# Four places for the differences, and a wait on the clip four blocks back, in the last stage of a graph kernel

**Profile.** One profiled execution on the slowest core, in us unless ns is written; L12 is line 12 of the kernel. 1 busy time (PEld: TensorE's weight loads), 2 busy tenths in 40 slices (PEclk: granted clock), 3 DMA queues, 4 the chain that ended last, 5 costly groups with the idle time before them and its releaser, 6 DMA issues.

```text
span 3263.8 us, 50020 instructions
## 1 busy us (share of the span) xinstructions
PE 2283.3 (70%) x12152; PEld 1856.9 (57%) x12152; DVE 1656.8 (51%) x6519; ACT 810.5 (25%) x2165; POOL 2495.1 (76%) x2066
## 2 busy tenths in 40 slices
PE   6777766777776666565564876776777677664998
PEld 5655555555554555555553876766767677661333
DVE  6676666666666444444442433333333333323998
ACT  3454444444442000000000000000000000002999
POOL 7777777777777888888888877778877878786443
PEclk8677777687776555555555877777777777776999
DMA  7777776776775555555554545545454554544897
GB/s 211 205 217 210 205 205 203 207 216 205 204 204 170 89 90 87 88 88 88 89 90 82 132 102 105 109 107 111 97 106 99 108 109 100 107 75 116 292 296 254
DMA packets 410483, 479.41 MB, mean 147 GB/s; under 512 B 164354, under 2 KB 253058, under 8 KB 410434
## 3 DMA queue, kind: packets, MB, share of 16 engines
q1 hardware_dynamic: 216946, 311.68, 32.8%
q0 software_dynamic: 150144, 64.19, 19.5%
q10 hardware_dynamic: 43344, 103.04, 8.3%
HBM read 298.26 MB, written 180.40 MB: 147 GB/s over the span
## 4 chain that ended last, share of the span: by engine, by line
POOL 55%; issue 20%; PE 9%; DMA 8%; DVE 5%; ACT 1%; SPq 0%; DVEq 0%; ACTq 0%; POOLq 0%
POOL early L438 19%; POOL ax L445 18%; POOL axe L445 11%; POOL hd L454 7%; DMA axe<-sums,addi_a 4%; DMA ax<-sums,addi_b 3%; PE pD L1039 1%; PE pQ L962 1%; DVE late L883 1%; PE pQ L1059 1%; PE pX L1061 1%; PE pX L1062 1%; PE pQ L1061 1%; PE pX L1059 1%; PE pQ L1062 1%
## 5 line engine op out<-in xcount | busy, mean ns | idle before, releaser
L438 POOL DMA_INDIRECT early<-in_x,gidx x782 | 759.3, 971 | 238.7 <-issue 237.1
L445 POOL DMA_INDIRECT ax<-sums,addi_b x391 | 616.4, 1577 | 132.9 <-issue 115.5
L445 POOL DMA_INDIRECT axe<-sums,addi_a x391 | 610.4, 1561 | 119.7 <-issue 107.3
L1039 PE MATMUL pD<-vals,early 128*128 128x64 f32 x1960 | 331.9, 344 | 311.6 <-ACT sums L591 311.2
L591 ACT ACTIVATE sums<-pD 128x256 f32<-128x256 f32 x196 | 75.1, 383 | 1862.1 <-DMA ax<-sums,addi_b 1116.4
L1039 PEld LDWEIGHTS pD<-vals,early 128*128 128x128 f32 x1960 | 318.4, 256 | 331.6 <-issue 331.6
L1017 PE MATMUL pB<-ident,middle 128*64 128x128 f32 x3136 | 463.3, 319 | 30.3 <-DMA middle<-axe 30.3
L454 POOL DMA_INDIRECT hd<-hsc,sput x391 | 381.9, 977 | 120.0 <-issue 114.9
L1017 PEld LDWEIGHTS pB<-ident,middle 128*64 128x64 f32 x3136 | 439.9, 166 | 39.4 <-issue 30.5
L852 DVE SCALAR_TENSOR_TENSOR early<-srow,scolf,pQ 128x128 f32<-128x128 int32 (+3 forms) x392 | 197.8, 541 | 506.1 <-PE pD L1039 506.1
L1039 PE MATMUL pD<-vals,late 128*128 128x64 f32 x784 | 190.2, 424 | 276.9 <-ACT sums L591 275.1
(11 more groups left out here) (119 smaller groups left out, 3285.8 us busy)
## 6 DMA issues: line engine op xcount, KB each, us to landing
srow<-in_src_row SPq DMA_DIRECT2D x294, 256.0 KB, 4.0
middle<-axe SPq DMA_DIRECT2D x392, 128.0 KB
axe<-zero ACTq DMA_DIRECT2D x96, 512.0 KB
late<-in_xt SPq DMA_DIRECT2D x98, 256.0 KB, 5.9
hd<-late SPq DMA_DIRECT2D x98, 256.0 KB, 2.1
ax<-zero ACTq DMA_DIRECT2D x98, 256.0 KB
keep<-nf_row SPq DMA_DIRECT2D x196, 128.0 KB, 3.2
late<-hd SPq DMA_DIRECT2D x98, 256.0 KB, 3.1
```

What stands on the lines that cost most here:

```text
L438: nc.gpsimd.indirect_dma_start(rows[:, r, g % G, half_row:half_row + D], None, x, at(gidx[:, b * 2 * G + g:b * 2 * G + g + 1])).then_inc(p ...
L445: nc.gpsimd.indirect_dma_start(table_, at(addi[ph][:, col:col + 1]), sums[:, b % 2, g, :], None, compute_op=ALU.add).then_inc(into, 16)
L1039: ins = nc.tensor.matmul(half(pD, q)[:, i * D:(i + 1) * D], lhs, vals[:, q, j * D:(j + 1) * D], start=(j == i), stop=(j == js[-1]))
```

**Timings so far.**

| | before |
|---|---|
| time, median of 3 runs | 3264.91 us (3264.84 to 3266.68) |
| profiled execution, its own time | 3265.53 us |
| its span | 3263.8 us |
| PE busy | 2283.3 us (70%) |
| DVE busy | 1656.8 us (51%) |
| ACT busy | 810.5 us (25%) |
| POOL busy | 2495.1 us (76%) |
| differences of the last stage, L485 POOL | x98, 124.0 us busy, mean 1266 ns |
| idle time of POOL before them | 140.6 us, of it 74.7 us ended by the load of `ax2` |

**Task.**

```python
x = _layernorm(x + _L0_gnn_ref(...), axis=-1)      # the table hd in the kernel
...
def _L1_gnn_ref(x, alpha_train, vals, rows, cols):
    alph = jnp.clip(jax.nn.sigmoid(alpha_train), 1e-07, 1.0 - 1e-07)
    ax = _spmm(vals, rows, cols, x, n)
    ax = alph * _spmm(vals, rows, cols, ax, n)     # the table ax2 in the kernel
    f = ax - x
    f = jnp.nan_to_num(f, nan=0.0, posinf=100000.0, neginf=-100000.0)
    return jnp.clip(f, -10.0, 10.0)
x = _layernorm(x + _L1_gnn_ref(...), axis=-1)
```

**Modification.** The buffer `fv` gets four places instead of two, GpSimd writes place `b % 4` and waits for the clips of block b - 4 instead of b - 2, and the clips read that place. The arena that holds the buffers of this stage grows from 10,000 to 10,600 words per partition.

```diff
-        carve, again = arena("late", 10000)
+        carve, again = arena("late", 10600)
...
         fh, fa, fo = (carve(P, RING, CH * D) for _ in range(3))
-        fv, fpos, fneg = (carve(P, 2, CH * D) for _ in range(3))
+        fv, fpos, fneg = carve(P, RING, CH * D), carve(P, 2, CH * D), carve(P, 2, CH * D)
...
             def difference(b, r, k):
                 pool.wait_ge(f_in[r], 32 * (k + 1))
-                after(pool, f_clip, done(b - 2))
-                nc.gpsimd.tensor_tensor(fv[:, r % 2, :], fa[:, r, :], fh[:, r, :], ALU.subtract).then_inc(f_diff, 1)
+                after(pool, f_clip, done(b - RING))
+                nc.gpsimd.tensor_tensor(fv[:, r, :], fa[:, r, :], fh[:, r, :], ALU.subtract).then_inc(f_diff, 1)
...
-                v.tensor_scalar(fpos[:, q, :], fv[:, q, :], 0.0, 10.0, ALU.max, ALU.min)
-                v.tensor_scalar(fneg[:, q, :], fv[:, q, :], 0.0, -10.0, ALU.min, ALU.max).then_inc(f_clip, 1)
+                v.tensor_scalar(fpos[:, q, :], fv[:, r, :], 0.0, 10.0, ALU.max, ALU.min)
+                v.tensor_scalar(fneg[:, q, :], fv[:, r, :], 0.0, -10.0, ALU.min, ALU.max).then_inc(f_clip, 1)
```

**After the run.** Change in run time: +0.95%.

| | before | after |
|---|---|---|
| time, median | 3264.91 us (5 runs, 3262.68 to 3268.64) | 3295.82 us (5 runs, 3294.92 to 3298.28) |
| ratio to before | | 1.0095, 95% interval 1.0082 to 1.0109 |
| profiled execution | 3265.53 us | 3295.04 us |
| its span | 3263.8 us | 3293.3 us |
| differences L485, busy | 124.0 us | 126.0 us |

The change made the kernel 30.9 us slower, 0.95%. The last stage starts at nearly the same moment (first difference at 2987.9 us before, 2986.8 us after), so the time is lost inside it: from its first difference to the end of the span it takes 275.9 us before and 306.5 us after.

What follows compares the result with a forecast made beforehand. The prediction took the last stage as bound by nearly full VectorE (29.21 of 30 us), with TensorE and ScalarE also nearly full: nothing removed, 23 collisions at about 0.9 us added, 3264.9 + 21 = 3286 us, range 3265 to 3316.

Steps and rivals of the forecast that it cites:

- Its sum: Last stage: nothing removed from the path, 21 us added by differences colliding with clips, 3264.9 + 21 = 3286 us.
- the half: Last stage: 23 of the 46 differences that had waited for a clip would land on VectorE's clips.
- the 0.9 us: Last stage: assumed loss for each of 23 colliding differences; a full collision was put at 1.06 us.
- up to 1.3 us earlier: Last stage: the 46 differences would start once data landed, over the shift and two clips, up to 1.3 us earlier.
- the prediction's own case for no loss: Last stage: data lands near the clips' end, differences hardly move, late ones catch up; 3264 us; same time given 0.17.
- its upper bound, 49 us: Last stage: slower rounds keep collisions going; all 46 differences collide at 1.06 us each, 49 us, 3314 us.

**Why the time went up, and what the prediction had right and wrong.**

The main cause: GpSimd's difference (`fa - fh`) holds up VectorE's shift (the multiply of L899) and its clips for as long as it runs. The old wait put every difference behind the clips of two blocks back, most of them beside bn_stats, which isn't held. Without it the difference starts as soon as its data lands, and it then lies over the shift, a multiply of two tensors of eight values a partition, which stands on the full engine. The 98 shifts took 49.1 us instead of 18.3 us, 30.8 us more, and the kernel took 30.9 us more (3295.82 against 3264.91 us).

The same account holds for each kernel that was run. Its fourth column is the busy time of the 98 shifts and 196 clips in the profiled execution, less the 102.5 us of the kernel before; the fifth is the length of the last stage in the same execution, from its first difference to the end of the span, less the 275.9 us of the kernel before; the change of time is between medians of the same comparison:

| what was changed | shifts | clips | shifts and clips more | last stage longer | time more |
|---|---|---|---|---|---|
| before | 18.3 | 42.2 + 42.0 | | | |
| the whole change | 49.1 | 43.7 + 43.7 | 34.0 us | 30.6 us | 30.9 us |
| four places, old wait | 16.7 | 42.2 + 42.0 | -1.6 us | -0.3 us | 0.8 us, not told apart from 0 |
| old places, a later wait that puts the difference over the shift | 67.8 | 42.2 + 41.6 | 49.1 us | 45.3 us | 50.0 us |
| whole change, reciprocal for the shift | 16.6 | 68.1 + 42.7 | 24.9 us | 25.3 us | 25.1 us |
| whole change, difference over half a block, 0.72 us | 13.1 | 41.7 + 41.6 | -6.1 us | -6.1 us | -4.9 us |
| whole change, but the old wait in the first 16 blocks | 42.1 | 41.8 + 42.8 | 24.2 us | 22.6 us | 23.6 us |

The lengthening of the stage follows that of the shifts and clips within 4 us in each row. That 49.1 and 50.0 us lie so close for the kernel with the later wait is chance: its profiled execution was 7 us shorter than its median.

Point by point:

- It said that the shorter wait gains nothing directly, as the difference isn't on the path: right. The difference was ready 2.5 us or more before its own clip at every block of the steady part before the change.
- It said that the old wait sets GpSimd's phase, and that without it the full engine is held: right in kind, and this is the cause. It read this from two places in the trace of before, a clip of 1.47 us under a difference and a late shift of 0.47 us that ended with its difference. The kind of loss could be foreseen from them, its size could not.
- Its sum took the 46 differences that had waited for a clip in 220 us of the trace, let half of them collide, at 0.9 us each, and came to 21 us. This term was mis-sized, and both of its factors were off; neither the half nor the 0.9 us came from a row. The count was too low: 81 shifts stood with 0.18 us or more, against 18 before, so 63 more; the 37 differences that had waited for their load in the same 220 us were not counted at all. The size was too high: a shift takes 0.133 us free (median before), so the excess is 49.1 - 13.0 = 36.1 us over the 81, 0.45 us each, where a full clip under a difference loses 1.06 us. That the forecast of 3286 us came near the measured 3295.8 us is in part luck, as the two errors offset each other.
- It put the collisions on the clips, or on the shift and the two clips: they are mostly on the shift, and the two clips took 3.2 us more in all. Once the shift is held to the end of the difference, the clips behind it come free. Clips were held at 1.4 to 1.5 us at six places, against two before, three of them at the very start of the stage.
- It let the differences start up to 1.3 us earlier. No row gives this number; it is close to GpSimd's mean idle time before those waits ended (55.8 us in 46), which says how long GpSimd had been idle and not how long the data had lain there. In the kernel before, from the ninth block on, the load of `ax2` landed a median 0.05 us before the clips of two blocks back ended, and never more than 1.02 us before. So the wait itself held back the differences by little, as the prediction's own case for no loss had it; in the changed kernel the same load landed a median 2.1 us before those clips ended. The difference started a median 0.15 us after their end before the change, and a median 1.96 us before it after the change, within 0.03 us of that in 82 of 96 blocks. That steady 1.96 us is the hold itself: the 1.27 us of the difference, 0.02 us until the shift ends, and 0.67 us for the two clips.
- It said that a slower round moves the landing earlier against the clips, which keeps collisions going: right, and by the landings this is what moved the differences that far. It is where the sum fell short: only its upper bound, 49 us, allowed for this loop. A block took 2.68 us before and 3.02 us after. At the slower pace the loads found emptier transfer engines (0.79 busy instead of 0.90) and landed in 3.1 us (median, from issue) instead of 4.3 us. A longer block and a faster load both put the next difference earlier, over the next shift. With the old wait kept for the first 16 blocks all but two shifts stayed free until about 3065 us, 0.13 us each, and then were held in nearly every block, median 0.51 to 0.55 us: the held phase builds up from a clean start. No run parts the longer block from the faster load.

The Trainium skill, page "SBUF — State Buffer", section "SBUF: two separate sides", calls the port pair that VectorE and GpSimd share an exclusive lock: an instruction of VectorE in a two-port mode, or with two SBUF inputs against a GpSimd operation that reads SBUF, and a GpSimd operation each hold it for their whole length, and the later one blocks. The traces agree in this: every held shift ended 0.02 to 0.03 us after the difference, the reciprocal and bn_stats under a difference kept their 0.18 and 1.14 us, and with the reciprocal in place of the shift the hold moved to the clip (0.70 us on average instead of 0.43).

**What to carry to other kernels.**

A semaphore wait on an engine with time to spare may be what keeps it out of the way of the full one; before loosening it, look at where in the full engine's cycle the spare engine will then run. A small instruction whose mean time is well above its minimum, and whose end coincides with the end of another engine's instruction, is held and not slow; here it showed as busy time and not as a wait. Such a hold in a ring of loads can feed itself, so count it for nearly every block and not for the share that collides at first; here a shorter instruction on the spare engine (0.72 instead of 1.27 us) left no shift held.

**What the runs showed of the hardware.**

The hold works in the other direction too, which I had not looked for. In the changed kernel two differences that came at the moment of a first clip were themselves stretched, to 1.87 and 1.91 us, while both clips ran at their usual 0.42 us. The first of them:

```profile
2999.18 0.42 DVE L908 TENSOR_SCALAR late<-late 128x512 f32<-128x512 f32 x1
2999.18 1.87 POOL L485 TENSOR_TENSOR late<-late 128x512 f32<-128x512 f32 x1 [5.02 <-DMA late<-ax]
2999.51 0.42 DVE L909 TENSOR_SCALAR late<-late 128x512 f32<-128x512 f32 x1
2999.85 1.14 DVE L883 BATCH_NORM_STATS2 late<-pQ 128x6 f32<-128x64 f32 x8
```

That is 0.6 us over its 1.27 us, close to the 0.67 us from the start of the first clip to the start of bn_stats (2999.18 to 2999.85). In the second of them the difference's record starts 0.03 us before the clip's (3001.71 and 3001.74 us), and it is still the difference that is stretched, so starts this close in the records do not tell which engine will be held. The stretched differences took no time from VectorE, whose clips kept their length; only the hold of VectorE did.
